# One GpSimd multiply over two batches becomes two multiplies over one batch each

## The chip, the cores and the metric

The kernel runs on one core of a Trainium2 chip. The metric is the device time of one execution in microseconds (us), lower is better. Times below come from timed runs, and from one profiled execution whose trace gives the start and length of the instructions on each engine: TensorE (PE; its weight loads are PEld), VectorE (DVE), ScalarE (ACT), GpSimd (POOL) and the DMA queue of SyncE (SP).

## The reference

The program is two layers: a state-space mixer with a gated MLP, then a linear attention and a mixture of experts, with layer norms between. The change lies in the recurrence of the first one, for 8 batches, 512 time steps, 512 inner channels and 128 states:

```
dA = jnp.exp(dt_t[:, :, None] * A_mean)
dB = dt_t[:, :, None] * B_t[:, None, :]
h = dA * h + dB * u_t[:, :, None]
y_t = jnp.einsum('bds,bs->bd', h, C_t)
```

The inputs have other sizes than the shapes named inside the reference's setup: x is 8 x 512 x 256, in float32.

## The kernel before, in words

The program has three phases. `project_phase` (about the first 275 us of the trace) makes the operands of the recurrence and stores them in DRAM. `stream_phase` (about 277 to 4650 us) runs the recurrence, and beside it, as "mix", the gated MLP and the attention of the chunk of time steps before. `expert_phase` runs the mixture of experts.

In `stream_phase` the state `h` lies in SBUF with the 128 states on the partitions, as [128, 2, 8 batches, 512 channels] in float32: two versions, one of even and one of odd time steps. A time step is handled as 4 **slots** (`GROUPS`) of two batches (`PAIR`), and as 2 **half steps** of four batches. 512 steps give 2048 slots and 1024 half steps. Time goes in 8 chunks of 64 steps; in the first chunk there is no mix.

The old state must be multiplied by the decay exp(-dt·A), and an outer product is added. The multiply is cut by channels:

- Channels 128 to 511 (`PCOLS` = 384) go to GpSimd: `decay_state(c, n)`, line 1611, one instruction for each slot, 128 partitions x 2 batches x 384. Its factor is the tile `decay`, a ring of 4 half steps (`RING`). SP fills a place of it by a DMA of 768 KB (`dt_rows`, line 713), once GpSimd has finished both slots that used it; ScalarE then takes the exponential in place (`exp_pool`, line 1263).
- Channels 0 to 127 (`DCOLS`) go to VectorE: `keep`, line 1639, one instruction for each half step, with a factor that TensorE spreads into PSUM (`e_rows`, line 883) and ScalarE exponentiates there (`exp_dve`, line 1268).

Then VectorE adds the outer product of the slot, which TensorE put into PSUM (`x_outer`, line 869): `add`, line 1649, over all 512 channels of two batches. TensorE contracts the new state with C (`contract`, line 895).

Counting semaphores hold these together. `decay_state` waits for `h_ok` (the add of the slot four before), for `decay_ok` (the exponential of its half step) and for `read_ok` (the contraction that read the version to be overwritten). It raises `pool_kept`, which `add` of the same slot and the DMA of the ring wait for. ScalarE issues the exponentials of half step k+3 in its loop at half step k, `exp_dve` ahead of `exp_pool`, and those of a half step wait for TensorE's `e_rows(k+3)`, which stands in TensorE's order behind the wait for the add of slot 2k. Each engine works through its instructions strictly in the order written: the mix work of TensorE, ScalarE and VectorE is put between these steps at fixed slots (`Z_AT`, `GATE_AT`, `H1_AT` and so on). GpSimd has no mix work.

Mix instructions of VectorE that read two SBUF tiles are line 1691 (gate times tanh), 1670, 1677, the scans at 1720 and 1725, 1731 and 1747.

Of the kernel before, what the change touches and what calls it, by code (L numbers as in the profile page):

```python
# [24 lines left out]
ALU = mybir.AluOpType  # L25
# [18 lines left out]
DCOLS = 128  # L44
# [411 lines left out]
PAIR = 2  # L456
# [12 lines left out]
RING = 4  # L469
# [116 lines left out]
def stream_phase(nc, bank, d, used):  # L586
# [9 lines left out]
    with ExitStack() as ctx:  # L596
        def sb(name, shape, dt=F32):
            return ctx.enter_context(nc.sbuf_tensor(name, shape, dt))

        def sem(name):  # L600
            used.append(nc.alloc_semaphore(name))
            return used[-1]
# [7 lines left out]
        decay = sb("s_decay", [P, RING, LANES, PCOLS])  # L610
        h = sb("s_h", [P, 2, BATCH, INNER])
# [49 lines left out]
        pool_kept = sem("s_pool_kept")  # L661
# [932 lines left out]
        @block.gpsimd  # L1594
        def _(pool):
            pool.memset(cdiag[:], 0.0).then_inc(diag_zeroed, 1)
            pool.sem_inc(pool_kept, DT_CREDIT)
            pool.memset(eps_ln, LN_EPS).then_inc(const_ok, 1)
            pool.memset(eps_rms, RMS_EPS).then_inc(const_ok, 1)
            pool.wait_ge(s3_in, 48)  # L1600
            for i in range(2):
                pool.tensor_tensor(w[:, 2 + i].rearrange("p (k d) -> p k d", d=DIM),
                                   w[:, i].rearrange("p (k d) -> p k d", d=DIM),
                                   k_["s3"][:].unsqueeze(1).broadcast_to([P, KH // 2, DIM]), ALU.mult
                                   ).then_inc(folded, 1)
            def decay_state(c, n):
                t, g, k = n // GROUPS, n % GROUPS, n // 2
                pool.wait_ge(h_ok, c * SLOTS + n + 1)
                pool.wait_ge(decay_ok, c * HALF_STEPS + k + 1)
                pool.wait_ge(read_ok, c * HALF_STEPS + READ_CREDIT + k - 3)  # L1610
                pool.tensor_tensor(h[:, t % 2, g * PAIR:(g + 1) * PAIR, DCOLS:],  # L1611
                                   decay[:, k % RING, g % 2 * PAIR:(g % 2 + 1) * PAIR],
                                   h[:, (t + 1) % 2, g * PAIR:(g + 1) * PAIR, DCOLS:], ALU.mult
                                   ).then_inc(pool_kept, 1)

            for c in range(CHUNKS):
                for n in range(SLOTS):
                    decay_state(c, n)
# [861 lines left out]
```

## Time and profile before

| what | value |
|---|---|
| timed runs | 5439.41 and 5424.06 us, median 5431.74 us |
| span of the profiled execution, first to last instruction | 5453.5 us |
| GpSimd busy in the span | 3994.4 us, of which line 1611 3705.8 us |
| TensorE, VectorE, ScalarE busy in the span | 4700.0, 3887.2, 3382.7 us |

The span of the profiled execution is 22 us (0.4%) above the median of the timed runs; the time of the profiled execution is listed in no other way. The share of an engine over the whole span mixes phases, so the stretch of the recurrence, 315 to 4330 us, has to be read by itself.

### The profile page before, as it was taken

To read this page: it belongs to the slowest core of one execution; us is meant where nothing else is said; L and a number is where in the kernel's file an instruction comes from. 1 tells how busy PE (TensorE), PEld (TensorE's weight loads), DVE (VectorE), ACT (ScalarE), POOL (GpSimd) and SP (SyncE) were. 2 spreads that over 40 slices of the span, in tenths; PEclk is the share of its full clock that TensorE was granted. 3 is DMA by queue.
4 is the path that set the end of the run, shared out by engine and by line. 5 is a ranking of instruction groups with operands and counts; after the bars stand their busy time and mean duration, and the time that the engine had idled before them with its cause. 6 is when DMAs were issued, how large, how long until landed. Compare 5 with 4: busy or idle time off the path is not lost. (4 is left out here: it accounts for less than half of the span.)

```text
span 5453.5 us, 69165 instructions
## 1 busy us (share of the span) xinstructions
PE 4700.0 (86%) x21182; PEld 1804.0 (33%) x21182; DVE 3887.2 (71%) x4378; ACT 3382.7 (62%) x3973; POOL 3994.4 (73%) x2350
## 2 busy tenths in 40 slices
PE   8569999998999899889989998899889887399992
PEld 4301112223223222222222222223222343388882
DVE  6868888888988898789889987988798621400003
ACT  6646666778777877777777777777867633011112
POOL 0079998998999899889989998899899700522224
PEclk9855558989999899899989998999899898599996
DMA  3367676776777677767767776677677521345553
GB/s 114 124 220 256 244 241 236 271 258 236 254 263 261 229 256 254 255 228 256 262 242 252 255 267 236 242 262 263 224 252 262 195 66 43 134 166 175 181 175 113
DMA packets 319255, 1189.13 MB, mean 218 GB/s; under 512 B 77424, under 2 KB 116976, under 8 KB 308912
## 3 DMA queue, kind: packets, MB, share of 16 engines
q1 hardware_dynamic: 296624, 1071.70, 55.8%
q0 software_dynamic: 22272, 113.00, 6.2%
q8 instruction: 182, 2.98, 0.2%
q14 instruction: 177, 1.45, 0.1%
HBM read 1129.21 MB, written 88.87 MB: 223 GB/s over the span
## 5 line engine op out<-in xcount | busy, mean ns | idle before, releaser
L1611 POOL TENSOR_TENSOR s_h<-s_decay,s_h 128x768 f32<-128x768 f32 x2048 | 3705.8, 1849 | 306.4 <-ACT s_decay L1263 283.8
L1649 DVE TENSOR_TENSOR s_h<-s_h,bank 128x1024 f32<-128x1024 f32 x2048 | 2469.8, 1215 | 394.6 <-POOL s_h L1611 210.9
L1263 ACT ACTIVATE s_decay<-s_decay,s_a_neg 128x1536 f32<-128x1536 f32 x1024 | 1606.4, 1569 | 204.1 <-DMA s_decay<-dt_rows 202.8
L895 PE MATMUL bank<-s_h,s_cdiag 128*32 128x512 f32 x8192 | 1259.5, 691 | 10.1 <-ACT s_y L1275 10.1
L1268 ACT ACTIVATE bank<-bank,s_a_neg 128x512 f32<-128x512 f32 x1024 | 672.5, 657 | 678.5 <-PE bank L883 676.0
L869 PE MATMUL bank<-s_vrow,s_brow 9*128 9x512 bf16 x4096 | 847.8, 423 | 277.5 <-DVE s_h L1649 248.5
L869 PEld LDWEIGHTS bank<-s_vrow,s_brow 9*128 9x128 bf16 x4096 | 209.1, 92 | 1504.9 <-issue 1501.6
L1639 DVE TENSOR_TENSOR s_h<-bank,s_h 128x512 f32<-128x512 f32 x1024 | 698.7, 682 | 2.3 <-ACT bank L1268 1.3
L1007 PE MATMUL bank<-m_mb,m_w 128*128 128x512 f32 x1024 | 519.9, 637 | 1.9 <-ACT m_u L1406 1.1
L993 PE MATMUL bank<-m_ma,m_w 128*128 128x512 f32 x1024 | 517.3, 634 | 0.0
L883 PE MATMUL bank<-s_drow,s_unit 3*128 3x512 bf16 x1024 | 433.1, 423 | 76.0 <-DMA s_drow<-dt_parts 46.9
L2172 ACT ACTIVATE e_hid<-bank 128x512 f32<-128x512 f32 x156 | 93.0, 597 | 462.8 <-PE bank L2048 462.8
L895 PEld LDWEIGHTS bank<-s_h,s_cdiag 128*32 128x32 f32 x8192 | 169.7, 114 | 404.5 <-issue 387.0
L2048 PE MATMUL bank<-e_pj,e_hid 128*128 128x256 f32 x1248 | 278.6, 381 | 12.0 <-issue 12.0
L2048 PE MATMUL bank<-e_cT,e_fc 128*128 128x256 f32 x1248 | 277.5, 381 | 0.8 <-DVE e_cT L2336 0.8
L883 PEld LDWEIGHTS bank<-s_drow,s_unit 3*128 3x128 bf16 x1024 | 96.4, 94 | 492.6 <-issue 469.0
L2048 PEld LDWEIGHTS bank<-e_pj,e_hid 128*128 128x128 f32 x1248 | 233.9, 190 | 50.5 <-issue 20.3
L2048 PEld LDWEIGHTS bank<-e_cT,e_fc 128*128 128x128 f32 x1248 | 238.2, 191 | 33.9 <-issue 1.2
L1007 PEld LDWEIGHTS bank<-m_mb,m_w 128*128 128x128 f32 x1024 | 181.6, 195 | 199.9 <-issue 197.7
L993 PEld LDWEIGHTS bank<-m_ma,m_w 128*128 128x128 f32 x1024 | 181.2, 194 | 200.3 <-issue 200.2
L1992 POOL MEMSET e_eps<- 128x1 f32 x1 | 0.1, 99 | 327.2 <-POOLq L2410 327.2
L2336 DVE COPY e_cT<-bank 128x256 f32<-128x256 f32 x39 | 16.6, 425 | 300.4 <-PE bank L2108 300.4
(220 smaller groups left out, 4035.4 us busy)
## 6 DMA issues: line engine op xcount, KB each, us to landing
s_decay<-dt_rows SPq DMA_DIRECT2D x1024, 768.0 KB, 5.4
m_w<-in_units SPq DMA_DIRECT2D x210, 512.0 KB, 5.2
s_vrow<-v_parts SPq DMA_DIRECT2D x1024, 36.0 KB
slots<-in_x_tiles SPq DMA_DIRECT2D x512, 64.0 KB, 4.3
s_brow<-b_parts SPq DMA_DIRECT2D x1024, 9.0 KB
v_parts<-p_part SPq DMA_DIRECT2D x24, 512.0 KB, 3.0
expert_out<-e_made SPq DMA_DIRECT2D x39, 256.0 KB, 6.2
m_w<-w_scaled SPq DMA_DIRECT2D x16, 512.0 KB, 3.7
```

Of the source, the lines that this page charges most:

```text
L869: mm = pe.matmul(bank[:, X0 + n % 2 * PAIR + b], brow[q:q + PAIRS, buf, hf, at * STATE:(at + 1) * STATE], vrow[q:q + PAIRS, buf, hf, at * ...
L883: pe.matmul(bank[:, E0 + hf], unit[q:q + PARTS], drow[q:q + PARTS, buf, t % STEPS], start=True, stop=True).then_inc(e_ps, 1)
L895: mm = pe.matmul(bank[q * 32:(q + 1) * 32, Y0], cdiag[:, hf * LANES + q, at * BLK:(at + 1) * BLK], h[:, t % 2, hf * LANES + q], start=(at ...
L993: mm = pe.matmul(bank[:, j % 4 if tail else M0], w[:, slot, k * P:(k + 1) * P], ma[:, k], start=(k == 0), stop=(k == KH - 1))
L1007: mm = pe.matmul(bank[:, j % 4 if tail else M0], w[:, slot, k * P:(k + 1) * P], mb[:, k], start=(k == 0), stop=(k == KH - 1))
L1263: act.activation(decay[:, k % RING], decay[:, k % RING], ACT.Exp, scale=a_neg[:, 1:2]).then_inc(decay_ok, 1)
L1268: act.activation(bank[:, E0 + k % HALVES], bank[:, E0 + k % HALVES], ACT.Exp, scale=a_neg[:, 1:2]).then_inc(e_ok, 1)
L1611: pool.tensor_tensor(h[:, t % 2, g * PAIR:(g + 1) * PAIR, DCOLS:], decay[:, k % RING, g % 2 * PAIR:(g % 2 + 1) * PAIR], h[:, (t + 1) % 2, ...
L1639: dve.tensor_tensor(h[:, t % 2, hf * LANES:(hf + 1) * LANES, 0:DCOLS], bank[:, E0 + hf].rearrange("p (b d) -> p b d", b=LANES), h[:, (t + ...
L1649: dve.tensor_tensor(h[:, t % 2, g * PAIR:(g + 1) * PAIR], h[:, t % 2, g * PAIR:(g + 1) * PAIR], bank[:, X0 + n % 2 * PAIR:X0 + (n % 2 + 1) ...
L2048: mm = pe.matmul(dst, lhs(k), rhs(k), start=(k == 0), stop=(k == n - 1))
L2172: act.activation(hid[:, r, 2 * m:2 * m + 2].rearrange("p m t -> p (m t)"), bank[:, m], ACT.Gelu).then_inc(up_ok, 1)
```

## The change

GpSimd's multiply of a slot is issued as two instructions, one for each batch, 128 x 384 each. The waits stay ahead of the first of them, the signal `pool_kept` is given by the second. The elements, the operands and their places stay as they are.

```diff
                 pool.wait_ge(h_ok, c * SLOTS + n + 1)
                 pool.wait_ge(decay_ok, c * HALF_STEPS + k + 1)
                 pool.wait_ge(read_ok, c * HALF_STEPS + READ_CREDIT + k - 3)
-                pool.tensor_tensor(h[:, t % 2, g * PAIR:(g + 1) * PAIR, DCOLS:],
-                                   decay[:, k % RING, g % 2 * PAIR:(g % 2 + 1) * PAIR],
-                                   h[:, (t + 1) % 2, g * PAIR:(g + 1) * PAIR, DCOLS:], ALU.mult
-                                   ).then_inc(pool_kept, 1)
+                for b in range(PAIR):
+                    last = pool.tensor_tensor(h[:, t % 2, g * PAIR + b, DCOLS:], decay[:, k % RING, g % 2 * PAIR + b],
+                                              h[:, (t + 1) % 2, g * PAIR + b, DCOLS:], ALU.mult)
+                last.then_inc(pool_kept, 1)
```

## Rows read from the trace of the kernel before

**Rows 1.** The page's busy times, and the chain that ended last, by engine.

```profile
PE 4700.0 (86%) x21182; PEld 1804.0 (33%) x21182; DVE 3887.2 (71%) x4378; ACT 3382.7 (62%) x3973; POOL 3994.4 (73%) x2350
...
PE 11%; issue 2%; POOL 1%; DVE 0%; DMA 0%; SPq 0%; ACT 0%; POOLq 0%; DVEq 0%; ACTq 0%
```

**Rows 2.** The page's costliest groups: busy us, mean ns, idle before and its releasers.

```profile
L1611 POOL TENSOR_TENSOR s_h<-s_decay,s_h 128x768 f32<-128x768 f32 x2048 | 3705.8, 1849 | 306.4 <-ACT s_decay L1263 283.8
L1649 DVE TENSOR_TENSOR s_h<-s_h,bank 128x1024 f32<-128x1024 f32 x2048 | 2469.8, 1215 | 394.6 <-POOL s_h L1611 210.9
```

**Rows 3.** GpSimd's waits, 300 to 4330 us: total us, times, longest.

```profile
POOL s_h L1611 <- ACT s_decay L1263: 283.8, 226, 7.8
...
POOL s_h L1611 <- DVE s_h L1649: 20.9, 16, 2.3
POOL s_h L1611 <- PE bank L895: 0.5, 1, 0.5
```

**Rows 4.** Busy time by stretch: length, PE, PEld, DVE, ACT, POOL, PE clock, DMA.

```profile
315.10:698.50 383.40, 362.17 (x1383) 49.92 (x1383) 321.17 (x321) 233.64 (x231) 382.69 (x217) 0.50 0.70 250
1358.00:1454.00 96.00, 88.84 (x425) 25.87 (x424) 90.62 (x94) 71.42 (x83) 87.83 (x48) 1.00 0.72 255
4330.00:5453.00 1123.00, 850.24 (x3502) 655.51 (x3494) 208.89 (x655) 257.88 (x475) 275.72 (x285) 0.86 0.38 128
```

**Rows 5.** GpSimd's timeline: start, length, count; in brackets the pause ahead.

```profile
310.53 4.63 POOL L1602 TENSOR_TENSOR m_w<-m_w,m_s 128x1024 f32<-128x1024 f32 x2 [29.78 <-DMA m_w<-in_units]
315.13 103.21 POOL L1611 TENSOR_TENSOR s_h<-s_decay,s_h 128x768 f32<-128x768 f32 x58
418.61 74.91 POOL L1611 TENSOR_TENSOR s_h<-s_decay,s_h 128x768 f32<-128x768 f32 x42 [0.26 <-ACT s_decay L1263]
...
4273.88 53.46 POOL L1611 TENSOR_TENSOR s_h<-s_decay,s_h 128x768 f32<-128x768 f32 x30 [1.02 <-ACT s_decay L1263]
```

**Rows 6.** Single lines on GpSimd: duration ns min/median/max.

```profile
L1602 POOL TENSOR_TENSOR m_w<-m_w,m_s x2: 2332/2332/2333, 310.5 to 312.8; 128x1024 f32<-128x1024 f32 x2
...
L1611 POOL TENSOR_TENSOR s_h<-s_decay,s_h x2048: 1790/1825/2791, 315.1 to 4325.5; 128x768 f32<-128x768 f32 x187
```

**Rows 7.** GpSimd's timeline at the start of the program: instructions of one element.

```profile
0.25 0.10 POOL L2469 MEMSET const-float32-0.0<- 128x1 f32 x1 [0.25 <-issue]
0.28 0.10 POOL L2469 MEMSET const-float32-1.0<- 128x1 f32 x1
0.30 0.11 POOL L2469 MEMSET const-bfloat16-1.0<- 128x1 bf16 x1
```

**Rows 8.** Timeline of a pause of GpSimd: the work ahead of it.

```profile
3477.91 2.34 DVE L1649 TENSOR_TENSOR s_h<-s_h,bank 128x1024 f32<-128x1024 f32 x2
3484.44 0.66 ACT L1268 ACTIVATE bank<-bank,s_a_neg 128x512 f32<-128x512 f32 x1 [1.40 <-PE bank L883]
3486.62 1.28 ACT L1339 ACT_TABLE_LOAD   x1
3490.50 1.57 ACT L1263 ACTIVATE s_decay<-s_decay,s_a_neg 128x1536 f32<-128x1536 f32 x1
3492.20 4.55 POOL L1611 TENSOR_TENSOR s_h<-s_decay,s_h 128x768 f32<-128x768 f32 x2 [0.84 <-ACT s_decay L1263]
```

**Rows 9.** GpSimd's timeline where runs of four repeat.

```profile
3440.90 7.17 POOL L1611 TENSOR_TENSOR s_h<-s_decay,s_h 128x768 f32<-128x768 f32 x4 [0.88 <-ACT s_decay L1263]
3448.90 7.19 POOL L1611 TENSOR_TENSOR s_h<-s_decay,s_h 128x768 f32<-128x768 f32 x4 [0.83 <-ACT s_decay L1263]
```

**Rows 10.** VectorE's groups with two SBUF inputs, 300 to 4335 us, largest first.

```profile
L1691 DVE SCALAR_TENSOR_TENSOR m_mb<-m_ma,m_mb 128x512 f32<-128x512 f32 x56 | 72.3, 1292 | 6.9 <-ACT m_ma L1336 6.9
L1725 DVE TENSOR_TENSOR_SCAN m_qk<-m_mask,m_u 128x520 f32<-128x520 f32 x12 | 49.1, 4090 | 0.0
```

**Rows 11.** The same two lines alone: duration ns min/median/max.

```profile
L1691 DVE SCALAR_TENSOR_TENSOR m_mb<-m_ma,m_mb x64: 681/1220/2155, 876.5 to 4431.3; 128x512 f32<-128x512 f32 x64
...
L1725 DVE TENSOR_TENSOR_SCAN m_qk<-m_mask,m_u x16: 1210/2484/7012, 1474.1 to 4618.8; 128x520 f32<-128x520 f32 x16
```

**Rows 12.** Timeline around one instruction of line 1691.

```profile
3446.25 1.82 POOL L1611 TENSOR_TENSOR s_h<-s_decay,s_h 128x768 f32<-128x768 f32 x1
3447.40 1.22 DVE L1691 SCALAR_TENSOR_TENSOR m_mb<-m_ma,m_mb 128x512 f32<-128x512 f32 x1
3448.54 1.21 DVE L1649 TENSOR_TENSOR s_h<-s_h,bank 128x1024 f32<-128x1024 f32 x1
```

## The prediction, made before the changed kernel was run

> **What bounds the kernel now.** I read the busy times first and the chain of work that ended last second. By shares TensorE leads (86%, GpSimd 73%), but the shares mix phases, and the chain followed back from the last instruction covers only some 14% of the span, the end of the experts, which the change doesn't touch [rows 1]. So I went to the recurrence, about 315 to 4330 us, by the costliest groups: the multiply at line 1611 is busy for 3705.8 us there and its engine idles for only 306.4 us before it; both make up the stage of 4012 us [rows 2]. The reader should see that GpSimd is the engine of this stage: in the first chunk it is busy for 382.69 of 383.40 us [rows 4]. VectorE's add waits 210.9 us for it [rows 2].
>
> Then the waits tell what the rest is. Of GpSimd's idle time 283.8 us end with the exponential of its factor (226 pauses), 20.9 us with VectorE's add, 0.5 us with TensorE [rows 3]. The timeline shows these as 243 pauses between unbroken runs, from 0.26 us at 418.61 to 1.02 us at 4273.88 [rows 5], and most runs are short. They come from mix work that holds up ScalarE or VectorE: at 3492.20 GpSimd pauses 0.84 us because a table load and a gelu went ahead of the exponential [rows 8]. Between 1358 and 1454 us VectorE is busy for 90.62 of 96 us [rows 4], and there a pause of about 0.83 us follows each run of four [rows 9]. Those pauses are what an added cost can hide in.
>
> **What is removed, added and moved.** Removed: 2048 multiplies of 768 elements a partition. Added: 4096 of 384. No element, wait, DMA or signal is added or moved past another; SP's queue and GpSimd's order of slots stay. Only the second half signals, so nothing is released earlier. If an instruction's time were proportional to its elements the change would cost nothing; its price is the part that doesn't shrink, once more for each slot.
>
> *The price of one more instruction.* What counts is the spacing of starts in an unbroken run, since instructions on GpSimd overlap a little: the 58 of the first run take 103.21 us, so (103.21-1.82)/57 = 1.779 us each, less than the shortest duration of 1.790 [rows 5, 6]. The only other multiply of two f32 tiles, 1024 elements at line 1602, has a spacing of (315.13-310.53)/2 = 2.300 us [rows 5]. A straight line through the two gives (2.300-1.779)/256 = 2.035 ns an element and 1.779-768x0.002035 = 0.216 us that don't depend on the size. The same line through the undisturbed durations, 2.332 and 1.790 [rows 6], gives 2.117 ns and 0.164 us; with the median 1.825 it gives 0.304 us. From below: one-element memsets start 0.03 us apart [rows 7], so an instruction can follow another almost freely when it has nothing to read. A cost below zero is excluded for GpSimd's own work: no element is saved. The bounds are 0.03 and 0.304 us; I take 0.19, the middle of 0.164 and 0.216, since line 1602 is the same operation with the same kinds of operands, and a memset reads none. The sum is 2048 x 0.19 = 389 us of GpSimd time.
>
> The Trainium skill, GPSIMD Engine Reference, section 3.1, states about 2.6 cycles an element for a two-input tensor_tensor at 1.2 GHz. An estimate by that page is 1.66 us for 768 elements, which would leave 0.13 us of the shortest duration, 1.79 us [rows 6], for the fixed part. The sum by it would be 258-117-25 = +116 us, 5548 us, close to rival B below; no row of this trace shows 384 elements.
>
> *What the pauses take back.* A pause means that another path was later than GpSimd's own. That path leaves GpSimd at an earlier slot: the exponential of half step k+3 stands behind the add of slot 2k, so at least the slots 2k+1 to 2k+5 are not on it. At 3492.20 the ScalarE work that was late began at 3484.44, behind adds that began at 3477.91 [rows 8]; (3492.20-0.84-3479)/1.78 is about seven slots. I take six, or as many as the run ahead has if it is shorter. A pause then shrinks by the price times those slots, and no further than to nothing. Over the 243 pauses, at 0.19 us: 106 vanish with 59 us in all, 137 shrink by 98 us in all, together 156 us. With five slots it is 148, with eight 169. So 389-156 = 233 us stay on the path. The runs of four beside the busy VectorE [rows 9] are the plainest case: 4 x 0.19 = 0.76 us fit into 0.83 us.
>
> *What VectorE may get back.* VectorE's operations on two SBUF tiles are longer than they need be: line 1691 takes 1292 ns in the mean [rows 10] and 681 at best [rows 11], the scan at 1725 4090 and 1210. One of 1691 began at 3447.40 while a multiply ran until 3448.07, and ended at 3448.62, 0.55 us after it [rows 12]: it waited for GpSimd. Seven such lines exceed their shortest by 139 us in the recurrence: 1691 by 56 x 0.611 = 34 us, 1725 by 12 x 2.88 = 35, the other five by the rest. With instructions of half the length the wait for the end of one may halve, some 65 us of VectorE's time. Little of VectorE's time is on the path; I count 25 us, with 0 and 65 as bounds. The Trainium skill, SBUF — State Buffer, section "SBUF: two separate sides", calls the port pair that GpSimd shares with two-input VectorE operations an exclusive lock, held for the whole instruction; the row of 1691 agrees in its 0.55 us, and it speaks for a gain here, not for a loss.
>
> *The sum.* 389-156-25 = 208 us in the span of 5453.5 us, all in the recurrence; the 1123 us behind it stay [rows 4]. The span lies 22 us above the median of the runs, 5431.74, and I put the same microseconds on the median: **5640 us**, 3.8% slower.
>
> **The rivals.**
> A, *no cost, so not slower*: the next instruction's start is hidden under the end of the one ahead, as the memsets show [rows 7], and a half takes half the time. The price is 0.03 us: 61-32-25 = +4 us, 5436 us. It speaks for it that starts are already closer than durations, against it that the spacing, which has this overlap in it, still isn't proportional to the size [rows 5]. It decides as soon as the price is below some 0.12 us: with 0.12 the sum is 246-112-25 = +109 us, the 2% that a measurement of this kernel can tell from no change.
> B, *half the price*: line 1602 ran at another time, on four short rows with a repeated operand, so the line through two points may be tilted. The middle of 0.03 and 0.216 is 0.12: 5541 us.
> C, *the other engines bind*: all 305 us of pauses are eaten, since a late exponential delays TensorE and VectorE as well, and the slack grows over longer ways than six slots. 389-305-25 = +59 us, 5491 us. VectorE's busy stretch [rows 4] speaks for it, the first chunk, with next to no pauses, against it.
> D, *a dearer instruction*: by the median duration 0.304 us, 623-200-25 = +398 us, 5830 us. Against it: the median holds disturbed instructions.
>
> **How the numbers follow.** Forecast 0.54, A 0.12, B 0.16, C 0.10, D 0.08. The forecast's own range, with the price from 0.164 with eight slots and all of VectorE's 65 us (336-155-65 = +116) to 0.216 with five and none of it (442-160 = +282), is 5548 to 5714. The range of 8 in 10 leaves out A and D and takes in B and C: 5480 to 5730. Slower by over 2% (above 5540 us) are the forecast, D and some two thirds of B: 0.72. Within 2% are A, C and the rest of B: 0.26. Faster by over 2% has no case of its own; 0.02 is kept for a larger gain of VectorE's.
>
> **What would show it.** The changed profile should have 4096 multiplies of 384 elements, with starts 0.98 us apart in unbroken runs (1.78/2 + 0.19/2), so about 4.0 ms busy; 0.90 says A, 0.95 says B, 1.04 says D. The first chunk, with no mix to hide in, should grow by the full price, 256 x 0.19 = 49 us. GpSimd's idle time should fall from 305 to about 150 us, the waits for the exponential first. Line 1691 should fall below 1.1 us. The stretch behind the recurrence should keep its length. I'd be wrong if a half multiply took half the time, if the pauses shrank by much more than the price times six, or if VectorE's two-input operations grew longer.

## The result, and the profile after

The changed kernel takes 5700.85 us (5700.80 and 5700.90) against 5431.74 us before: ratio 1.0492, 95% interval 1.0466 to 1.0518, so 269 us slower. The forecast was 5640 us with a range of 5480 to 5730. The span of the profiled execution grew from 5453.5 to 5698.9 us, by 245.4 us; that is less than 269 because the profiled execution of the kernel before lies 22 us above the median of its runs.

The page's costliest groups after the change, in answer to [rows 2]:

```profile
L1612 POOL TENSOR_TENSOR s_h<-s_decay,s_h 128x384 f32<-128x384 f32 x4096 | 4005.6, 1043 | 251.0 <-DVE s_h L1649 121.3
L1649 DVE TENSOR_TENSOR s_h<-s_h,bank 128x1024 f32<-128x1024 f32 x2048 | 2478.2, 1217 | 583.2 <-POOL s_h L1612 342.0
```

The reader should do this subtraction first: GpSimd's multiplies are busy for 4005.6-3705.8 = 299.8 us longer, and GpSimd idles 306.4-251.0 = 55.4 us less. That is 244.4 us, the whole growth of the span. The stretch behind the recurrence kept its length: from GpSimd's last multiply to the end it is 5453.5-4327.3 = 1126 us before ([rows 5]: 4273.88+53.46) and 5698.9-4574.6 = 1124 us after.

GpSimd's waits after the change, in answer to [rows 3]:

```profile
POOL s_h L1612 <- DVE s_h L1649: 121.3, 79, 3.6
POOL s_h L1612 <- issue: 64.8, 58, 4.6
POOL s_h L1612 <- ACT s_decay L1263: 64.0, 16, 6.3
```

The labels of this view have to be taken with care: "issue" marks a wait whose end the view can't place, and some pauses are put down to the wrong engine. One of the pauses marked "issue", with ScalarE's work ahead of it:

```profile
1590.48 1.56 ACT L1263 ACTIVATE s_decay<-s_decay,s_a_neg 128x1536 f32<-128x1536 f32 x1
1592.18 8.17 POOL L1612 TENSOR_TENSOR s_h<-s_decay,s_h 128x384 f32<-128x384 f32 x8 [1.00 <-issue]
```

The exponential ends at 1592.04, and GpSimd starts 0.14 us later, as it did 0.13 us behind one before the change [rows 8]. I set each pause against the two ends that its multiply needs, the exponential of its half step and the add four slots back. Every one of the changed kernel's 153 pauses ends 0.13 us behind the exponential (115 pauses, 191 us) or 0.08 us behind the add (38 pauses, 59 us); before, these were 231 pauses with 286 us and 12 with 19 us. So the pauses for the exponential, which were to hide the price, did shrink, by 95 us and not by the 220 us that the labels suggest, and those for VectorE's add grew by 40 us.

GpSimd's timeline in the first chunk, in answer to [rows 5]:

```profile
315.80 2.34 POOL L1602 TENSOR_TENSOR m_w<-m_w,m_s 128x1024 f32<-128x1024 f32 x1
318.10 82.53 POOL L1612 TENSOR_TENSOR s_h<-s_decay,s_h 128x384 f32<-128x384 f32 x86
```

The spacing is (82.53-1.0)/85 = 0.959 us, 1.918 us a slot against 1.779. One more instruction costs 0.140 us (before rounding), not 0.19.

VectorE's timeline around one scan of the attention, GpSimd's beside it:

```profile
1511.01 7.58 DVE L1720 TENSOR_TENSOR_SCAN m_qk<-m_mask,m_u 128x520 f32<-128x520 f32 x1
1518.51 1.19 DVE L1649 TENSOR_TENSOR s_h<-s_h,bank 128x1024 f32<-128x1024 f32 x1
...
1505.94 11.54 POOL L1612 TENSOR_TENSOR s_h<-s_decay,s_h 128x384 f32<-128x384 f32 x12
1519.78 1.00 POOL L1612 TENSOR_TENSOR s_h<-s_decay,s_h 128x384 f32<-128x384 f32 x1 [2.29 <-DVE s_h L1649]
```

The scan takes 1.21 us at best. Here it stands in VectorE for 7.58 us, from 1511.01 to 1518.59; GpSimd's run ends at 1517.48, and the scan ends 1.1 us later, about a scan's own length. It got through only when GpSimd had no slot left to multiply, because VectorE's adds stood behind the scan. Then GpSimd had to wait 2.29 us for the add. This happened before the change too (the longest scan of line 1725 took 7.012 us [rows 11]), but less often. VectorE's groups after the change:

```profile
L1691 DVE SCALAR_TENSOR_TENSOR m_mb<-m_ma,m_mb 128x512 f32<-128x512 f32 x56 | 62.1, 1110 | 6.9 <-ACT m_ma L1336 6.9
L1725 DVE TENSOR_TENSOR_SCAN m_qk<-m_mask,m_u 128x520 f32<-128x520 f32 x12 | 52.9, 4411 | 0.0
L1741 DVE SCALAR_TENSOR_TENSOR m_u<-m_qk 128x512 f32<-128x512 f32 x12 | 49.7, 4140 | 0.0
L1720 DVE TENSOR_TENSOR_SCAN m_qk<-m_mask,m_u 128x520 f32<-128x520 f32 x12 | 47.8, 3986 | 0.0
```

Line 1691 fell from 1292 to 1110 ns, as forecast, though not quite below the 1.1 us named ahead. The scan at 1725 rose from 4090 [rows 10] to 4411 ns, the one at 1720 from 2207 to 3986, the division at 1741 from 1410 to 4140. The signature "VectorE's two-input operations grow longer", named ahead as one that would make the prediction wrong, is there for the long ones.

The durations in the trace fall into two groups. Of the 191 operations on two SBUF tiles in the recurrence (nine lines, named with the runs without them), 160 are at most 0.85 us longer than the shortest of their line, which is less than one multiply of GpSimd. All but one of the 143 of these that began beside a multiply ended about one own length behind its end, as line 1691 does in [rows 12]. The other 31 are 2.8 to 6.4 us longer, and there is nothing in between. In each of the 31, GpSimd's unbroken run ended during the operation, and the operation ended one own length, less about 0.1 us, behind the end of that run. Before the change 15 of the 191 were longer by more than one multiply.

### The profile page after: what moved, and what is told of

It reads as the page before. It is cut to its first block and busy times, and to the rows that moved or that the text cites. A ratio compares the mean times of both kernels' runs of the same rounds, so it can differ in the third digit from the quotient of the medians.

```text
span 5698.9 us, 71213 instructions
## 1 busy us (share of the span) xinstructions
PE 4797.1 (84%) x21182; PEld 1831.5 (32%) x21182; DVE 3979.3 (70%) x4378; ACT 3389.4 (59%) x3973; POOL 4293.7 (75%) x4398
## 5 line engine op out<-in xcount | busy, mean ns | idle before, releaser
L1612 POOL TENSOR_TENSOR s_h<-s_decay,s_h 128x384 f32<-128x384 f32 x4096 | 4005.6, 1043 | 251.0 <-DVE s_h L1649 121.3
L895 PE MATMUL bank<-s_h,s_cdiag 128*32 128x512 f32 x8192 | 1282.6, 703 | 3.4 <-ACT s_y L1275 2.6
L1007 PE MATMUL bank<-m_mb,m_w 128*128 128x512 f32 x1024 | 540.0, 658 | 0.9 <-ACT m_mb L1341 0.9
L993 PE MATMUL bank<-m_ma,m_w 128*128 128x512 f32 x1024 | 535.7, 653 | 0.0
L2002 POOL DMA_INDIRECT e_pj<-in_pj,e_rows x39 | 37.0, 948 | 259.4 <-PE bank L2048 242.6
```

Of the source, the lines that this page charges most:

```text
L895: mm = pe.matmul(bank[q * 32:(q + 1) * 32, Y0], cdiag[:, hf * LANES + q, at * BLK:(at + 1) * BLK], h[:, t % 2, hf * LANES + q], start=(at ...
L993: mm = pe.matmul(bank[:, j % 4 if tail else M0], w[:, slot, k * P:(k + 1) * P], ma[:, k], start=(k == 0), stop=(k == KH - 1))
L1007: mm = pe.matmul(bank[:, j % 4 if tail else M0], w[:, slot, k * P:(k + 1) * P], mb[:, k], start=(k == 0), stop=(k == KH - 1))
L1612: last = pool.tensor_tensor(h[:, t % 2, g * PAIR + b, DCOLS:], decay[:, k % RING, g % 2 * PAIR + b], h[:, (t + 1) % 2, g * PAIR + b, DCOLS ...
```

## The experiments

Two theories stood: **fixed price** (each instruction of GpSimd costs 0.14 us whatever its size, and the pauses take some of it back) and **lock** (back-to-back multiplies shut out VectorE's operations on two SBUF tiles, which makes the cost larger than the price). They don't exclude each other; the runs had to say how much belongs to each. The kernel before was timed beside each group: medians 5433.19, 5428.94 and 5437.64 us. In the cuts of code below, "..." stands for lines that are left out, among them the one multiply that is replaced.

**Four instructions a slot.**

```diff
...
+                for b in range(PAIR):
+                    for q in range(2):
+                        cols = slice(q * PCOLS // 2, (q + 1) * PCOLS // 2)
+                        last = pool.tensor_tensor(h[:, t % 2, g * PAIR + b, DCOLS:][:, cols],
+                                                  decay[:, k % RING, g % 2 * PAIR + b, cols],
+                                                  h[:, (t + 1) % 2, g * PAIR + b, DCOLS:][:, cols], ALU.mult)
+                last.then_inc(pool_kept, 1)
```

> GpSimd's multiply of a slot as four instructions of 128x192 instead of one of 128x768. Theory 'fixed price': spacing in the first chunk was 1.779 us for 768 elements and 0.960 us for 384, so one instruction costs 0.14 us plus 2.134 ns an element; 192 should be spaced 0.55 us apart, 2.20 us a slot, 0.42 us more than before, and the stage grows by some 700 to 860 us (6130 to 6290 us). Rival 'it is the lock': most of what the change cost comes from VectorE's two-input operations being shut out, which cannot grow in proportion; then the time is nearer 5900 us. Rival 'rows': what costs is something of the one-batch form; then 192 is not on that line.

GpSimd's timeline at the start of the recurrence, then VectorE's costliest two-input group (lines are moved by the edit, 1694 is 1691 of before):

```profile
315.01 60.09 POOL L1614 TENSOR_TENSOR s_h<-s_decay,s_h 128x192 f32<-128x192 f32 x109
```

```profile
L1694 DVE SCALAR_TENSOR_TENSOR m_mb<-m_ma,m_mb 128x512 f32<-128x512 f32 x64 | 173.4, 2709 | 20.8 <-ACT m_ma L1336 20.8
```

The spacing is (60.09-0.6)/108 = 0.551 us, the 0.55 that the straight line said: the price is fixed and has nothing to do with the form. Yet the time is 6384.62 us (one run), above all that was expected: 4 x 0.551-1.779 = 0.425 us on 2048 slots are 870 us, and the kernel lost 951. The short instructions shut VectorE out more, not less: line 1691 is at 2709 ns, and 86 of the 191 operations are longer than their shortest by more than one multiply.

**Two instructions, cut by channels.**

```diff
...
+                for q in range(2):
+                    lo, hi = q * PCOLS // 2, (q + 1) * PCOLS // 2
+                    last = pool.tensor_tensor(h[:, t % 2, g * PAIR:(g + 1) * PAIR, DCOLS + lo:DCOLS + hi],
+                                              decay[:, k % RING, g % 2 * PAIR:(g % 2 + 1) * PAIR, lo:hi],
+                                              h[:, (t + 1) % 2, g * PAIR:(g + 1) * PAIR, DCOLS + lo:DCOLS + hi], ALU.mult)
+                last.then_inc(pool_kept, 1)
```

> Two instructions a slot as in the change, but cut by channels: each over both batches and 192 channels, 2x192 elements a partition. Fixed price: the number of instructions alone counts, spacing 0.96 us and 5700 us, as for the change. Rival 'rows': a cut that has two short rows in each instruction costs more than one that has one row of 384; spacing 1.0 us or more and over 5750 us.

5701.56 us, ratio 1.0505 (1.0482 to 1.0529), the same as the change. Its first run on GpSimd:

```profile
314.39 61.50 POOL L1613 TENSOR_TENSOR s_h<-s_decay,s_h 128x384 f32<-128x384 f32 x64
```

(61.50-1.0)/63 = 0.960 us. Which way the 768 elements are cut doesn't matter; the rival of the rows falls.

**The cut in the first chunk alone.** The other chunks keep the one instruction of before.

```diff
+                if c:
...
+                    return
+                for b in range(PAIR):
...
```

> The cut of the change in the first chunk alone (256 of 2048 slots, no mix work beside it). Fixed price with nothing to hide it: 256 x 0.14 = +36 us, 0.7%, about 5468 us, spacing 0.96 us there. Rival 'lock': the cost of the change lies in the chunks with mix work; then this is within 10 us of before.

5466.22 us, ratio 1.0075 (1.0052 to 1.0097): 33 us more, against 256 x 0.140 = 36 expected. In this chunk there is next to no pause to hide in (0.5 us in all before) and no operation on two SBUF tiles, and the plain price comes out.

**One instruction for each half step.** It waits for the adds of both slots and signals both at its end.

```diff
+                pool.wait_ge(h_ok, c * SLOTS + 2 * k + 2)
...
+                pool.tensor_tensor(h[:, t % 2, hf * LANES:(hf + 1) * LANES, DCOLS:], decay[:, k % RING],
+                                   h[:, (t + 1) % 2, hf * LANES:(hf + 1) * LANES, DCOLS:], ALU.mult
+                                   ).then_inc(pool_kept, 2)
...
```

> The other direction: one multiply over four batches (128x1536) for each half step, 1024 instead of 2048 instructions, the signal given for both slots at once. Fixed price: spacing 0.14 + 1536 x 0.002134 = 3.42 us against 3.56 us, so 18 us less in the first chunk and 143 us less GpSimd time in all; 5290 to 5420 us if nothing else binds. Rival 'late signal': the add of a half step's first slot waits for all four batches, the two adds and the keep take 3.1 us of VectorE, and GpSimd's next but one needs them within one multiply of 3.42 us; any mix work of VectorE then makes GpSimd pause, and the time is 5500 to 5900 us.

5569.69 us, ratio 1.0257 (1.0236 to 1.0279): slower, by the rival of the late signal. Its first run, and its group:

```profile
317.48 58.07 POOL L1621 TENSOR_TENSOR s_h<-s_decay,s_h 128x1536 f32<-128x1536 f32 x17
```

```profile
L1621 POOL TENSOR_TENSOR s_h<-s_decay,s_h 128x1536 f32<-128x1536 f32 x1024 | 3552.2, 3491 | 575.0 <-DVE s_h L1658 268.8 <-ACT s_decay L1263 251.6 <-PE bank L895 49.5
```

(58.07-3.44)/16 = 3.414 us, where the line said 3.42. GpSimd's work fell by 154 us, but its pauses rose from 306 to 575 us, for VectorE's add above all. No operation of VectorE on two SBUF tiles is longer than its shortest by more than one of these long multiplies.

**Without VectorE's operations on two SBUF tiles, before and changed.** In both kernels the operations at lines 1664, 1670, 1677, 1691, 1720, 1725, 1731, 1741 and 1747 are replaced by memsets of the same outputs to 1.0, so that part of the mix work is left out. Lines 1664 and 1741 read two SBUF tiles too, though the list ahead of the prediction doesn't have them.

```diff
-                dve.tensor_tensor_scan(cw(c), mask[:], u_runs[:, c], 0.0, ALU.mult, ALU.add).then_inc(S("cw_ok"), 1)
+                dve.memset(cw(c), 1.0).then_inc(S("cw_ok"), 1)
```

> The kernel before with VectorE's mix operations that read two SBUF tiles (lines 1664, 1670, 1677, 1691, 1720, 1725, 1731, 1741, 1747) replaced by memsets of the same outputs to 1.0, so that part of the computation is left out. Theory 'lock': these are what GpSimd shuts out and is shut out by; without them GpSimd's stretched multiplies (mean 1849 against 1790 ns) and part of its pauses go: 60 to 130 us less than before, 5300 to 5370 us. Rival 'price only': little changes, over 5400 us.

> The changed kernel with the same operations replaced by memsets, the same part left out. Theory 'lock and price': the extra spacing 2048 x 0.14 = 287 us stays, less what the pauses take back, and no new pauses of VectorE's making come, so that the distance to the kernel before without pairs is 150 to 220 us, clearly less than the 269 us of the change. Rival 'price only': the lock plays no part and the distance is again some 250 us or more.

Before without them: 5380.45 us, 48 us below the 5428.94 beside it (ratio 0.9905, 0.9884 to 0.9927), a little less than the 60 expected at the lower end. Changed without them: 5517.55 us (1.0159, 1.0137 to 1.0181). The distance is 137 us instead of 269, below the 150 to 220 expected. GpSimd's groups, first of before without them, then of the changed kernel without them:

```profile
L1611 POOL TENSOR_TENSOR s_h<-s_decay,s_h 128x768 f32<-128x768 f32 x2048 | 3659.2, 1833 | 279.5 <-ACT s_decay L1263 266.6 <-DVE s_h L1649 9.0 <-PE bank L895 3.0
```

```profile
L1612 POOL TENSOR_TENSOR s_h<-s_decay,s_h 128x384 f32<-128x384 f32 x4096 | 3946.6, 1010 | 144.0 <-DVE s_h L1649 72.0 <-issue 69.2
```

This pair is the clean account of the price: busy time grows by 287.4 us, which is 2048 x 0.140 to the microsecond, and the pauses give back 135.5 us. By the ends of the waits, as above, the pauses for the exponential fall from 274 to 139 us, and next to none is for the add (5 and 3 us). So the price net of the pauses is 152 us in these two traces and 137 us by the medians, about half of the change's cost. The other 132 us exist only where VectorE has operations on two SBUF tiles. This split goes by medians; the spans of the four profiled executions, of which one lies 22 us and one 6 us above its median, give 145 and 100 us. Those operations cost 48 us in the kernel before and 183 us (5700.85-5517.55) in the changed one; this difference holds their own work as well as their waits, so the gaps below were made.

**A gap between the halves.**

```diff
...
+                    if b == 0:
+                        half.then_inc(half_kept, 1)
+                        pool.wait_ge(half_kept, c * SLOTS + n + 1)
...
```

Here `half` is the multiply just issued.

> The changed kernel, but the second half of a slot waits for a signal of the first half, so that GpSimd has nothing in flight for a moment in every slot. Theory 'lock': VectorE's two-input operations get in at that moment; the scan at 1720 falls from a mean of 3.99 us to below 2.3, line 1741 from 4.14 to below 2, GpSimd's pauses behind VectorE's add from 121 to below 40 us. The price is the latency of a signal, 0.05 to 0.2 us on 2048 slots, 100 to 400 us, so the time is 5700 to 6050 us. Rival: the long scans have another cause; then they stay near 4 us.

5771.73 us, ratio 1.0626 (1.0599 to 1.0653). The scans (1724 and 1729 here) and GpSimd's first run:

```profile
L1724 DVE TENSOR_TENSOR_SCAN m_qk<-m_mask,m_u 128x520 f32<-128x520 f32 x16 | 24.7, 1555 | 0.0
L1729 DVE TENSOR_TENSOR_SCAN m_qk<-m_mask,m_u 128x520 f32<-128x520 f32 x16 | 24.7, 1555 | 0.0
```

```profile
317.32 83.53 POOL L1613 TENSOR_TENSOR s_h<-s_decay,s_h 128x384 f32<-128x384 f32 x82
```

The scans fall to 1555 ns, close to their 1210, and the pauses labelled with VectorE's add from 121.3 to 41.6 us, just above the 40 expected; by the ends of the waits those for the add fall from 59 to 0.3 us. None of the 191 operations is longer than its shortest by one multiply any more. A wait for a signal between two instructions of the same engine is enough to let VectorE in. The spacing is (83.53-1.0)/81 = 1.019 us, so a gap costs 2 x (1.019-0.959) = 0.12 us, on 2048 slots up to 246 us. In all the kernel is only 71 us slower than the changed one.

**The same gap near the scans only, in the kernel before and in the changed one.**

```diff
+            open_at = set()
+            for at in (*CW_AT, *CKV_AT, *DEN_AT, *DIV_AT, *SILU_SWI_AT, *SPREAD_AT):
+                open_at |= {at + 1, at + 2, at + 3, at + 4}
...
+                if c and n in open_at:
+                    pool.wait_ge(pool_kept, c * SLOTS + DT_CREDIT + n)
```

> The kernel before (one instruction a slot), but in chunks 1 to 7, in the four slots behind each scan, denominator, division, swiglu silu and shift of VectorE, GpSimd waits for its own multiply ahead to be done before the next. Theory 'lock': VectorE's scan at 1725 falls from 4.09 us to about 2, line 1747 from 2.62 to below 1.8, and the stalls of 2.29 us behind a shut-out scan go; the price is the latency of a signal in some 50 of 256 slots; in all 0 to 60 us less than before (5370 to 5430 us). Rival 'latency': the wait costs more than the stalls, up to 60 us more.

> The changed kernel (two instructions a slot), with GpSimd waiting for its own multiply ahead in the four slots behind each scan, denominator, division, swiglu silu and shift of VectorE in chunks 1 to 7: 51 of 256 slots, a gap costs about 0.117 us by the run with a gap in every slot, 357 x 0.117 = 42 us. Theory 'lock': the distance of the change, 269 us, fell to 137 us without two-input operations; the long ones among them are the ones that stall, so that opening the way for them gives back most of the 132 us: 5590 to 5650 us, with the scans below 2 us in the mean and GpSimd's pauses behind VectorE's add below 60 us. Rival 'the operations themselves': what the run without them saved was their own work; then the gaps only cost, 5700 to 5745 us.

In the kernel before: 5433.80 us, ratio 1.0002 (0.9989 to 1.0015). The line 1725 falls to 1451 ns over its 16 instances, and none of the 191 operations is kept out for more than one multiply. But the time is the same, just above the 5370 to 5430 expected: if the opened way gave something, the price ate it. In the changed kernel: 5616.52 us, 1.0323 (1.0298 to 1.0349), 84 us better than the change as it stood, with all the arithmetic done. Its scans and the division (1747, line 1741 of before), then GpSimd's waits:

```profile
L1726 DVE TENSOR_TENSOR_SCAN m_qk<-m_mask,m_u 128x520 f32<-128x520 f32 x16 | 24.7, 1556 | 0.0
L1731 DVE TENSOR_TENSOR_SCAN m_qk<-m_mask,m_u 128x520 f32<-128x520 f32 x16 | 24.7, 1556 | 0.0
L1747 DVE SCALAR_TENSOR_TENSOR m_u<-m_qk 128x512 f32<-128x512 f32 x16 | 19.2, 1210 | 0.0
```

```profile
POOL s_h L1618 <- DVE s_h L1655: 57.6, 26, 6.9
POOL s_h L1618 <- issue: 48.6, 51, 3.5
...
POOL s_h L1618 <- ACT s_decay L1263: 6.2, 9, 1.6
```

An added wait makes a kernel 84 us faster, and again none of the 191 operations is longer than its shortest by one multiply. This shows that a good part of the change's cost was VectorE being shut out, and not the price of the instructions or the work of the scans. The kernel is still 179 us above the one before; 357 gaps of some 0.12 us are about 42 of these, an estimate, and the 137 left are what the change cost without the two-input operations.

**The gap in two slots instead of four, kernel before.**

```diff
-                open_at |= {at + 1, at + 2, at + 3, at + 4}
+                open_at |= {at + 2, at + 3}
```

> The kernel before with the gap in two slots instead of four behind each of the same operations. If the gap near the scans came out even because its price (42 us) ate what the opened way gave, half the gaps cost 20 us and the way is opened as often: 5395 to 5425 us. If VectorE's operations come at other slots than these two, nothing is gained: 5425 to 5450 us.

5429.24 us against 5437.64 beside it, ratio 0.9980 (0.9966 to 0.9994). That is above the 5395 to 5425 expected of half the gaps, in the range of "nothing is gained". The 8 us are as much as the medians of the kernel before differ between the groups, so no gain is shown.

## Why the prediction came out as it did

- *GpSimd bounds the recurrence, and a longer multiply is paid there.* Right; the growth of the span is GpSimd's busy time less its pauses, to 1 us.
- *The price of one more instruction, 0.19 us.* Mis-sized: 0.140 us, 287 us in all instead of 389. The fault lies in the line through 768 and 1024 elements: with the measured 192, 384, 768 and 1536 (0.551, 0.959, 1.779, 3.414 us) it is 0.14 us plus 2.13 ns an element, and line 1602 would be spaced 2.32 us and is 2.30. An error of 25 ns at one point, stretched over three times the distance, made 0.216 of 0.140; the line through the durations, 0.164, was nearer. The Trainium skill, GPSIMD Engine Reference, section 3.1, gives about 2.6 cycles an element; 2.13 ns are 2.56 cycles at its 1.2 GHz, so the runs agree with it, and the fixed part that was left by it, 0.13 us, was nearer than the line's.
- *The pauses take back 156 us by price times six slots.* The rule was sound: with the same pauses and 0.14 us it gives 127 us, and 135.5 us were measured where nothing else interferes. In the changed kernel itself only 55 us show, since pauses behind the late VectorE came.
- *VectorE gets back 25 us.* Wrong in sign; this is the step that failed. Some 132 us were lost in its place. Waits of line 1691 did get shorter by 0.18 us, since most operations that find GpSimd busy get in at the end of one multiply, and that comes sooner. But 31 operations instead of 15, the scans and divisions above all, missed that end and stood until GpSimd ran out of work. The bounds of this term, 0 and 65 us of gain, excluded a loss without a reason for it.
- *The Trainium skill, SBUF — State Buffer, section "SBUF: two separate sides".* It states a lock held for a whole instruction; by that, halves should free VectorE sooner. The 160 short cases, line 1691 among them, agree with it. The scan of 7.58 us shows more than it states: it was kept out over some seven multiplies, so while GpSimd runs back to back VectorE need not get in at the end of an instruction.
- *The rivals.* A's price (0.03 us) and B's (0.12 us) both lie below the measured one: B's was the closest to the truth, but its time, 5541 us, misses the loss of VectorE. C is refuted, the pauses shrank by 55 us and not 305; D's 0.304 us too.
- The forecast of +208 us came as near to +269 as it did because errors opposed each other, and that is luck: 102 us too much for the instructions against some 157 us missing for VectorE (132 lost where 25 were to be gained) and 20 us that the pauses took back less. These add up to 75 us too little, against the 61 by which the forecast missed; the rest is about what traces and medians of the pair above differ by.

What stays open: at which boundary between two multiplies VectorE gets in, and why it misses others. The first of the scans in the same chunk, at 1497, took 1.25 us, the next 7.58, beside one unbroken run of GpSimd. More and shorter instructions make it worse: 15, 31 and 86 of the 191 operations are kept out for more than one multiply with one, two and four instructions a slot, and none with one for each half step. The single lines don't follow evenly (line 1691 at 1216, 1057 and 2709 ns over its 64 instances for one, two and four).

## What to carry to other kernels

Where an engine is bound, an instruction has a price beside its elements; take it from start-to-start spacings at two sizes far apart, and charge it only for the slots that no other path bypasses. Before counting a shared resource as a gain, ask what frees it: here the end of an instruction did so for most operations, but only a pause of the other engine for the rest, and cutting the work finer made the rest more. A wait of 0.12 us in the right 51 of 256 slots gave 84 us back. Merging has a price too: the wider instruction saved 154 us of GpSimd's time and lost 269 us in longer pauses, since it waits for two adds and signals late. And take a label in a table of waits for a hint only: here the ends of the instructions told which engine GpSimd had waited for.

## What was not expected of the hardware

An operation of VectorE on two SBUF tiles can be kept out over many GpSimd instructions on end, so that a scan of 1.21 us stood for 7.58 us here, and even one of four elements a partition (the shift at line 1664) took up to 5.68 us in the changed kernel. GpSimd waiting for its own instruction ahead costs about 0.12 us and ends such waits: the changed kernel's scans fell from 3.3 and 3.6 us to 1.56 us over their 16 instances.
